# Row maxima of attention turned by VectorE instead of by TensorE, and added as shifts that cross the row tiles

## What was changed

The maxima of a visit now stand in four neighbouring columns of a 32-wide block. VectorE transposes this in blocks of 32 x 32, which leaves the rows of queries cut into four groups of 32 partitions, and multiplies by a 0/1 mask so that both 64-row halves of the array can be used. Each half of the array then holds the maxima of 64 of each 128 queries, for both heads. So a batch's shift takes two pairs of matmuls instead of one: one pair "crossed" (a row half writes the bank of the other head), which now opens the accumulation ahead of `score_keys`, and one uncrossed behind it. The multiplication by the identity on TensorE and ScalarE's copy of its result are gone. In their place ScalarE copies the key sums to SBUF, and VectorE inverts them there in two halves, the second one visit later. In the opening of an attention the low parts of K1 and Q1 come later on VectorE.

```diff
-            def turn_maxima(n, c, to):
-                pe.wait_ge(maxed, step_n(n, 2 * c + 2))
-                for s in range(seq_tiles):
-                    m = nc.tensor.matmul(to[0:head_dim + 2, s * P:(s + 1) * P],
-                                         neg_wide[:, s, :], ident_r[:], start=True, stop=True, skip_group_check=True)
-                m.then_inc(rows_turned, 1)
-
-            def shift(n, b):
-                for hh in range(2):
-                    to = score_t_of(b, hh).rearrange("p (k q) -> p k q", q=seq)
-                    rows = max_rows[heads_of(hh), None, :].broadcast_to([head_dim, seq_tiles, seq])
-                    m = nc.tensor.matmul(to, pick[heads_of(hh), b % 2, :], rows,
-                                         start=False, stop=True, skip_group_check=True)
-                m.then_inc(shifted, 1)
+            def shift(n, b, crossed):
+                to = [score_t_of(b, hh).rearrange("p (k s a q) -> p k s (a q)", k=seq_tiles, s=seq_tiles, a=2)
+                      for hh in range(2)]
+                for rows in range(2):
+                    hh = 1 - rows if crossed else rows
+                    at = heads_of(rows)
+                    moving = max_rows[at].rearrange("p s a q -> p s (a q)")
+                    m = nc.tensor.matmul(to[hh][:, :, :, 64 * rows:64 * (rows + 1)], pick[at, (b % 2) * 2 + hh, :],
+                                         moving[:, None].broadcast_to([head_dim, seq_tiles, seq_tiles, 64]),
+                                         start=crossed, stop=not crossed, skip_group_check=True)
+                m.then_inc(crossing_done if crossed else shifted, 1)
...
             def score_visit(n, c, after, values=None):
...
+                pe.wait_ge(rows_out, visit_n(n, c) + 1)
                 if opening:
-                    pe.wait_ge(qk_lo_out, proj_n(n, 4))
-                    turn_maxima(n, c, pv_bank)
                     for j in (v_chunks - 4, v_chunks - 3):
                         pe.wait_ge(*v_out_by(values, j))
+                    pe.wait_ge(qk_lo_out, proj_n(n, 2))
+                else:
+                    pe.wait_ge(exped, step_n(n, 2 * c))
+                    pe.wait_ge(qk_lo_out, proj_n(n, 2 * c + (4 if after is not None else 2)))
+                if values is None:
+                    pe.wait_ge(sums_out, visit_n(n, c) - 1)
+                shift(n, 2 * c, True)
+                if not opening:
+                    shift(n, 2 * c + 1, True)
+                if not late and after is not None:
+                    score_rows(*after)
+                pe.wait_ge(crossing_done, step_n(n, 2 * c) + 1)
                 score_keys(n, 2 * c)
...
+                shift(n, 2 * c, False)
+                if late:
+                    score_rows(*after)
+                pe.wait_ge(crossing_done, step_n(n, 2 * c) + 2)
                 score_keys(n, 2 * c + 1)
-                shift(n, 2 * c + 1)
+                shift(n, 2 * c + 1, False)
...
-            def maxima_out(n, c, turned):
-                act.wait_ge(rows_turned, visit_n(n, c) + 1)
-                nc.scalar.activation(max_rows[0:head_dim + 2, :], turned[0:head_dim + 2, 0:seq],
-                                     ACT.Copy).then_inc(rows_out, 1)
+            def copy_sums(n, c, sums=score_t_bank[2], first=False):
+                v = visit_n(n, c)
+                act.wait_ge(sum_made, v + 1)
+                if not first:
+                    act.wait_ge(inverted, v * 2)
+                nc.scalar.activation(sums_sb[:], sums[:, 0:2 * P], ACT.Copy).then_inc(sums_out, 1)
...
+            def turn_maxima(n, c):
                 v = visit_n(n, c)
-                dve.wait_ge(sum_made, v + 1)
-                if reused:
+                dve.wait_ge(maxed, step_n(n, 2 * c + 2))
+                nc.vector.transpose(neg_turned[:].rearrange("p s q -> p (s q)"),
+                                    neg_wide[:].rearrange("p s q -> p (s q)")).then_inc(neg_turned_done, 1)
+                dve.wait_ge(neg_turned_done, v + 1)
+                nc.vector.tensor_tensor(max_rows[:], neg_turned[:, :, None, :].broadcast_to([P, seq_tiles, 2, 32]),
+                                        block_of[:, None, :, None].broadcast_to([P, seq_tiles, 2, 32]),
+                                        ALU.mult).then_inc(rows_out, 1)
+
+            def invert(n, c, r, reused=True):
+                v = visit_n(n, c)
+                dve.wait_ge(sums_out, v + 1)
+                if reused and r == 0:
                     dve.wait_ge(inv_spread[c], n * 64)
-                nc.vector.reciprocal(inv_rows[:, c, :], sums[:, 0:2 * P]).then_inc(inverted, 1)
-
-            def visit(n, c, projects, weighed=True, scores=True, first=False):
-                if scores:
-                    for b in (2 - 2 * c, 3 - 2 * c):
-                        maxima(n + c, b)
+                at = slice(r * P, (r + 1) * P)
+                nc.vector.reciprocal(inv_rows[:, c, at], sums_sb[:, at]).then_inc(inverted, 1)
+
+            def visit(n, c, projects=True, weighed=True, first=False):
+                sums_of = (n, 0) if c == 1 else (n - 1, 1)
+                maxima(n + c, 2 - 2 * c)
+                if not weighed:
+                    qk_low(n, K1, True)
+                    qk_low(n, Q1, True)
+                if weighed and not first:
+                    invert(n - 1, c, 1)
+                maxima(n + c, 3 - 2 * c)
+                turn_maxima(*((n, 1) if c == 0 else (n + 1, 0)))
                 if projects:
                     qk_low(n + 1, 2 * c)
                     qk_low(n + 1, 2 * c + 1)
                 if weighed:
-                    invert(*((n, 0) if c == 1 else (n - 1, 1)), reused=not first,
-                           sums=score_t_bank[2] if projects else proj_bank)
+                    invert(*sums_of, 0, reused=not first)
+                if not projects:
+                    invert(*sums_of, 1)
```

More of the change, by code:

```diff
@@ L98, in transformer_kernel @@
         v_sb = sb("v_sb", [P, tiles, inner])
-        ident_r = sb("ident_r", [P, P], F32R)
         ones = sb("ones", [P, 32])
-        pick = sb("pick", [P, 2, P], F32R)
-        neg_wide = sb("neg_wide", [P, seq_tiles, head_dim + 2], F32R)
-        max_rows = sb("max_rows", [P, seq], F32R)
+        sel = sb("sel", [P, 2, 32])
+        pick = sb("pick", [P, 4, P], F32R)
+        block_of = sb("block_of", [P, 2])
+        neg_wide = sb("neg_wide", [P, seq_tiles, 32])
+        neg_turned = sb("neg_turned", [P, seq_tiles, 32])
+        max_rows = sb("max_rows", [P, seq_tiles, 2, 32], F32R)
+        sums_sb = sb("sums_sb", [P, 2 * P])
         probs_t = sb("probs_t", [P, batches, 2, seq_tiles, seq])
@@ L148, in transformer_kernel @@
         shifted, exped, key_summed = sem("shifted"), sem("exped"), sem("key_summed")
-        rows_turned, rows_out = sem("rows_turned"), sem("rows_out")
+        neg_turned_done, rows_out = sem("neg_turned_done"), sem("rows_out")
+        sums_out, sel_made = sem("sums_out"), sem("sel_made")
+        crossing_done = sem("crossing_done")
         rows_ready = sem("rows_ready")
@@ L299, in spread_inverse @@
                 v = visit_n(n, c)
-                sp.wait_ge(inverted, v + 1)
+                sp.wait_ge(inverted, v * 2 + 2)
                 sp.wait_ge(heads_scaled, max(v, 1))
@@ L348, in _ @@
             pool.memset(neg_wide[:].bitcast(F32), 0.0).then_inc(rows_ready, 1)
-            pool.memset(max_rows[:].bitcast(F32), 0.0).then_inc(rows_ready, 1)
+            pool.memset(block_of[:], 0.0).then_inc(sel_made, 1)
             pool.wait_ge(ident_ready, 1)
[L351 to L354, removed]
+            pool.tensor_tensor(sel[:], ident[:, 0:64].rearrange("p (a j) -> p a j", j=32),
+                               ident[:, 64:128].rearrange("p (a j) -> p a j", j=32), ALU.add).then_inc(sel_made, 1)
+            pool.wait_ge(sel_made, 2)
+            for a in range(4):
+                pool.memset(block_of[32 * a:32 * (a + 1), a % 2:a % 2 + 1], 1.0).then_inc(rows_ready, 1)
+            marks = [sel[:, a, 0:4, None].broadcast_to([P, 4, P]) for a in range(2)]
+            pool.wait_ge(rows_ready, 5)
+            pool.tensor_tensor(pick[:], marks[0], marks[1], ALU.add).then_inc(rows_ready, 1)
             pool.dma_start(rows_all[:], rows.rearrange("a n -> (a n)").partition_broadcast(P)
@@ L560, in score_keys @@
                                                  k[heads_of(hh), keys], q[heads_of(hh), qs],
-                                                 start=(kt == 0 and part == 0), stop=False, skip_group_check=True)
+                                                 start=False, stop=False, skip_group_check=True)
                 return m
-            def turn_maxima(n, c, to):
-                pe.wait_ge(maxed, step_n(n, 2 * c + 2))
-                for s in range(seq_tiles):
-                    m = nc.tensor.matmul(to[0:head_dim + 2, s * P:(s + 1) * P],
```

(70 more changed lines are left out.)

## What the kernel has to compute

```
q, k, v = h @ wq, cond @ wk, cond @ wv          # 16 heads of 64
attn = softmax(einsum('bqhd,bkhd->bhqk', q, k) * 64 ** -0.5)
out  = einsum('bhqk,bkhd->bqhd', attn, v).reshape(B, Sq, 1024) @ wo + bo
x    = out + x
...
ff = a * gelu(gate, approximate=False) @ w_ff2 + b_ff2
```

## The kernel as it stood

| | before |
|---|---|
| median of 3 runs | 602.88 us (602.85 to 603.08) |
| profiled execution | 603.22 us, span 601.4 us |
| PE (matmul) busy | 581.4 us, 97% |
| DVE (VectorE) busy | 438.2 us, 73% |
| ACT (ScalarE) busy | 319.4 us, 53% |
| POOL (GpSimd) busy | 333.6 us, 55% |
| granted TensorE clock | 0.999 |
| chain that ended last | PE 91%, DVE 6%, ACT 1%, DMA 1%, issue 1% |

### Profiler output for the unedited kernel

The page is one execution under the profiler, slowest core; times in us unless marked ns, Lnnn a source line. Parts: engine busy times, 40 slices in busy tenths (PEclk is TensorE's granted clock), DMA queues, the critical chain, the costliest instruction groups (busy, mean ns, idle before and its releaser), DMA issues.

```text
span 601.4 us, 17540 instructions
## 1 busy us (share of the span) xinstructions
PE 581.4 (97%) x6877; PEld 455.9 (76%) x6877; DVE 438.2 (73%) x666; ACT 319.4 (53%) x481; POOL 333.6 (55%) x405
## 2 busy tenths in 40 slices
PE   5989999999989999999998999999998999999997
PEld 3767777779767777779877777777886777777886
DVE  6767887855777888754876888788466788878473
ACT  2656656641656656641465665665255665565242
POOL 5346766783266775684122567777624566766430
PEclk9999999999999999999999999999999999999999
DMA  5002322230002311241000132223200131121201
GB/s 193 1 3 68 84 72 62 52 110 19 1 1 64 87 47 38 48 120 27 1 2 1 32 90 68 68 58 95 58 2 1 26 82 38 36 50 40 56 1 36
DMA packets 33397, 29.10 MB, mean 48 GB/s; under 512 B 6384, under 2 KB 29936, under 8 KB 33328
## 3 DMA queue, kind: packets, MB, share of 16 engines
q1 hardware_dynamic: 32064, 27.28, 17.0%
q10 hardware_dynamic: 1184, 0.41, 0.3%
q0 software_dynamic: 80, 0.39, 0.2%
HBM read 10.76 MB, written 0.52 MB: 19 GB/s over the span
## 4 chain that ended last, share of the span: by engine, by line
PE 91%; DVE 6%; ACT 1%; DMA 1%; issue 1%
PE pv L601 18%; PE score_t L559 15%; PE score L681 10%; PE score_t L475 9%; PE score L544 7%; PE proj L475 7%; PE score_t L587 5%; PE score_t L480 5%; PE score_t L577 5%; PE proj L480 3%; DVE neg_wide L1077 2%; PE score_t L568 1%; PE proj L810 1%; PE pv L810 1%; PE score L475 1%; PE score L490 1%
## 5 line engine op out<-in xcount | busy, mean ns | idle before, releaser
L412 POOL TENSOR_TENSOR key_sum<-probs_t 128x512 f32<-128x512 f32 x128 | 163.1, 1286 | 112.5 <-ACT probs_t L880 112.5
L1077 DVE TENSOR_REDUCE neg_wide<-score 128x4 fp32r<-128x1024 f32 x128 | 154.7, 1208 | 62.9 <-PE score L544 62.9
L880 ACT ACTIVATE probs_t<-score_t 128x1024 f32<-128x1024 f32 x128 | 125.7, 1024 | 45.6 <-PE score_t L577 45.6
L601 PE MATMUL pv<-probs_t,v_sb 128*32 128x256 f32 x2048 | 122.3, 379 | 0.0
L1085 DVE RECIPROCAL inv_rows<-score_t 128x256 f32<-128x256 f32 x56 | 97.9, 1748 | 17.3 <-PE score_t L587 17.3
L891 ACT ACTIVATE heads_t<-pv 128x512 f32 (+1 forms) x64 | 38.2, 597 | 134.5 <-PE pv L601 134.5
L422 POOL TENSOR_TENSOR heads_t<-heads_t,inv_wide 128x512 f32 (+1 forms) x64 | 82.2, 1284 | 25.3 <-ACT heads_t L891 11.4
L601 PEld LDWEIGHTS pv<-probs_t,v_sb 128*32 128x32 f32 x2048 | 64.9, 110 | 33.4
L559 PE MATMUL score_t<-q_hi,k_lo 64*128 64x256 f32 x512 | 74.4, 283 | 5.5 <-DVE k_lo L1068 5.5
L559 PE MATMUL score_t<-q_hi,k_hi 64*128 64x256 f32 x512 | 73.5, 279 | 0.0
L559 PE MATMUL score_t<-q_lo,k_hi 64*128 64x256 f32 x512 | 73.3, 278 | 0.0
(11 more groups left out here) (137 smaller groups left out, 930.4 us busy)
## 6 DMA issues: line engine op xcount, KB each, us to landing
inv_wide<-inv_rows SPq DMA_DIRECT2D x256, 64.0 KB, 2.0
wq_raw<-in_wq_dram SPq DMA_DIRECT2D x8, 256.0 KB, 3.5
wo_sb<-in_wo_dram SPq DMA_DIRECT2D x32, 64.0 KB, 2.1
wv_raw<-in_wv_self_dram SPq DMA_DIRECT2D x4, 256.0 KB, 4.3
wk_raw<-in_wk_self_dram SPq DMA_DIRECT2D x4, 256.0 KB, 4.8
w_up_raw<-in_w_up_dram SPq DMA_DIRECT2D x4, 256.0 KB, 2.9
wv_raw<-in_wv_cross_dram SPq DMA_DIRECT2D x4, 192.0 KB, 2.6
wk_raw<-in_wk_cross_dram SPq DMA_DIRECT2D x4, 192.0 KB, 2.8
```

The lines of the kernel that those rows point to most:

```text
L412: pool.tensor_tensor(key_sum[:, b], p[:, :, 0, :], p[:, :, 1, :], ALU.add).then_inc(key_summed, 1)
L601: m = nc.tensor.matmul(pv_bank[32 * j:32 * (j + 1), r * seq:(r + 1) * seq], v_sb[:, b * seq_tiles + kt, at:at + 32], probs_t[:, b, hh, kt, :],
L880: nc.scalar.activation(probs_t[:, b].rearrange("p h k q -> p (h k q)"), score_t[:, (b % 2) * 1024:(b % 2 + 1) * 1024], ACT.Exp).then_inc(e ...
L1077: nc.vector.tensor_reduce(to, score[:].rearrange("p (h s k) -> p h s k", h=2, k=seq), AX.X, ALU.max, negate=True).then_inc(maxed, 1)
```

## On the chip

The kernel now needs 2.4% more time.

The changed kernel takes 616.89 us (median of 4 runs, 615.9 to 618.81) against 602.87 us: ratio 1.0236, 95% interval 1.021 to 1.0262. It is slower by 14 us.

A forecast was written before the change was run, and what follows sets the result against it. TensorE, busy 97% of the span, was taken as the bound. Saving 13.4 us, returning 1 us and 1.6 us, and gaining 2 to 3 us in openings gave net about 13 us: 590 us, 8 times in 10 585 to 598 us.

The forecast's parts named there:

- VectorE must keep up: VectorE, each visit: 5.55 us of work plus perhaps 0.5 us makes 6.1 us against a 6.36 us period, margin 0.26 us.
- The side I called the strongest: VectorE, before k's low part: 0.6 us extra makes the period 6.65 us, kernel about 608 us; slower by over 0.2%: 0.08.
- The turn's slot: TensorE, each visit: removing the identity multiplication saves 0.21 us, 13.4 us over 64 visits.
- The shift: TensorE: two pairs of 256 columns cost 0.24 us against 0.23 us for one of 512; 1 us back over 128 times.
- The openings: Four attention openings: less waiting for VectorE before first scores, as two low parts move behind; gain 2 to 3 us.
- Sums to SBUF, reciprocal in halves, the later inverses: ScalarE's sums copy replaces its maxima copy; VectorE reciprocals 1.75 us per visit; inverses reach GpSimd some 2 us later, about when needed.

## Review

### Why the prediction was wrong

The prediction was 590 us (585 to 598), faster; measured was 616.89 us against 602.87 us, slower.

**The main cause.** The mask operation on VectorE, which reads and writes SBUF, is held while GpSimd runs its 1.28 us additions of the key sums: it takes 0.29 us alone and up to 1.35 us beside them, ending 0.15 us after the addition. That happened to 29 of 64 masks. The low part of k stands behind the mask on VectorE and lets TensorE start the next visit, so about 1.05 us of delay became 0.57 us of TensorE waiting (visits of 7.05 us instead of 6.48, 21 of the 48 in the loops). With one wait added that moves GpSimd's second key sum behind the mask, and every instruction of the other engines left as it was, the kernel took 598.42 us against 603.22 us for the kernel before: 18.5 us less than the change, and a single mask held. With the mask on ScalarE and GpSimd's order unchanged it took 600.48 us. With the transpose and the mask added to the kernel before (603.07 us) as idle work it took 612.01 us, and with two transposes 602.94 us.

This agrees with the Trainium skill, SBUF — State Buffer, "SBUF: two separate sides", where VectorE and GpSimd share one pair of ports as an exclusive lock held for the whole instruction, taken by a VectorE operation in a two-port mode, or by one with two SBUF inputs against a GpSimd operation that reads SBUF. The trace agrees: the mask has two SBUF inputs, the key sum reads SBUF, and all 29 held masks ended 0.15 us behind the addition. The Trainium skill, VectorE: DVE Perf Modes, "The perf-mode tier table", gives fp32 `tensor_scalar` in SBUF a rate of 2x and says that it has all modes. A two-port mode would explain why the mask with one tensor input and a factor per partition was held too (1.41 us a pair; 624.45 us for the kernel). That it ran in that mode no run here shows.

**The granted clock has a small part in it.** The executions of the changed kernel ran at 0.989 to 0.994, those of the kernel before at 0.999 to 1.0. The profiled execution has three stretches of 3.41 us at half clock, each 0.4 to 1.5 us behind a wait of TensorE of 2.0 us for the low part of k in the opening of an attention. There the mask was held as well; the kernel before waits 1.4 us at these places and has no such stretch. One costs 0.84 us, by two equal distances with and without it (42.93 and 42.09 us), so three cost an estimated 2.5 of the 14 us. With the masks free, three of four executions ran at 0.999 to 1.0. So the lower clock came with the holds, but the waits of 1.5 us that are left were also followed by two stretches in the fourth execution.

**The step that failed: "VectorE must keep up".** It added up busy times, 5.55 us and perhaps 0.5 us more, and compared the sum with the period, 6.36 us. The sum was right (transpose 0.24 us, mask 0.29 us, reciprocals 1.88 instead of 1.75 us, together 0.66 us), and the margin was enough for it: with the holds gone VectorE keeps up. What it lacked was that an operation's time depends on what another engine does at that moment. The side I called the strongest, "the new operations cost 0.6 us more than I take", with visits of 6.65 us and 608 us for the kernel, had the right path. But it supposed more work in every visit, and what happened was a hold of about 1.05 us in some of them; that the loops' visits came to 6.72 us on average, near its 6.65, is luck, and I gave it little weight.

The hold was to be seen in the trace of the kernel before. The timeline of VectorE and GpSimd there, in a layer norm, which is the stage where VectorE works on SBUF alone:

```profile
142.52 1.27 POOL L422 TENSOR_TENSOR heads_t<-heads_t,inv_wide 128x512 f32<-128x512 f32 x1 [3.82 <-ACT heads_t L891]
142.66 1.15 DVE L1015 SCALAR_TENSOR_TENSOR half_root<-newton,half_root 128x4 f32<-128x4 f32 x1
143.73 0.15 DVE L1015 SCALAR_TENSOR_TENSOR rstd<-newton,rstd 128x4 f32<-128x4 f32 x1
```

Four elements per partition take 1.15 us beside GpSimd's 1.27 us multiplication and 0.15 us right behind it. In the visits of the old kernel each VectorE operation had its input in PSUM, so nothing there met GpSimd this way. The change brought the first one that did.

**The turn's slot, mis-sized.** The turn is the multiplication by the identity that left TensorE. I took 93.43 - 93.22 = 0.21 us from the start of its matmuls to the start of the key sums' and removed all of it. The projection's last matmul starts at 92.99 us there, so the key sums started 0.44 us behind it. The same two in the changed kernel:

```profile
95.56 0.39 PE L489 MATMUL score_t<-h_lo,wp_hi 128*128 128x512 f32 x1
95.88 0.32 PE L592 MATMUL score_t<-key_sum,ones 128*32 128x128 f32 x4
```

They lie 95.88 - 95.56 = 0.32 us apart. Without the turn, the step from the 128-row projection to the 32-column key sums takes 0.09 us longer than the step to the turn did. So an undisturbed visit went from 6.57 to 6.48 us, by 0.09 to 0.12 us and not by 0.21. Over 64 visits that is about 6 to 8 us and not 13.4 us; with the key sum held back, all distances between visits inside the attentions together fell from 378.3 to 373.4 us, by 4.9 us. This is most of why even that kernel stands at 598.42 us and not at 590.

**The shift, right.** I took the split of one shift into two pairs of matmuls to cost almost nothing. Pairs of 256 columns follow each other every 0.12 us, as forecast, and the shifts of a visit with its first rough scores did not take longer: 0.34 + 0.23 + 0.12 + 0.12 us now, 0.34 + 0.23 + 0.24 us before.

**The openings, part right.** I forecast a gain of 2 to 3 us from the low parts of K1 and Q1 that move behind the maxima. With the key sum held back, putting them ahead again made the kernel 3.5 us slower (601.9 against 598.42 us). About 1.7 us of this is an estimate for two more stretches at half clock, which leaves about 2 us for the order. But the openings as a whole did not get shorter: with the key sum held back, the distances inside the attentions gain 4.9 us, and in the executions at full clock the span is 601.4 - 596.6 = 4.8 us shorter, no more. So what the move gives is lost again outside the loops; I read it as due to the longer chain through transpose, mask and crossed shift there, but that was not tried.

**Sums to SBUF, reciprocal in halves, the later inverses: free.** All of it is in the kernel of 598.42 us too. GpSimd waits longer for the inverses (45.3 us in all in the changed kernel), but TensorE never waits for it in the loops.

### What to carry to other kernels

Before moving work to VectorE, ask not only whether its busy time fits but what GpSimd runs at that moment: the mask of 0.29 us, which reads and writes only SBUF, took as long as GpSimd's addition had left, up to 1.35 us. Operations with an operand in PSUM, transposes and reciprocals were not held here, and ScalarE was not. Where an operation was, one wait that orders the two engines was enough. In a trace, compare the minimum and the maximum of a group of equal instructions: 1.15 us beside 0.16 us in a small operation of the layer norm was the warning here.

When a matmul is taken out, its price is the change in the distance between its neighbours (0.44 to 0.32 us here), not the distance to the next one (0.21 us).

When TensorE's waits grow, look at its granted clock: what seems to be the cost of a wait can hold stretches at half clock behind it.

### What the runs showed of the hardware that was not expected

- A held VectorE operation is not slowed in proportion to the overlap. All 29 held masks ended 0.15 us after GpSimd's addition (103.78 against 103.63 us), whether they had started 0.08 us into it (1.34 us long) or 0.49 us (0.94 us long), and each is visible as one long instruction. Between two GpSimd additions back to back it can slip through: with the mask as idle work in the kernel before it took 0.26 us where it started 1.19 us after the first of two key sums, while in the changed kernel it took 1.34 us where it started 1.34 us after the first. The boundary is narrow: the mask with one tensor input was held for 1.39 us where it started 1.20 us after the first.
- A `tensor_scalar` with one fp32 tensor input was held as well (up to 1.39 us for 128x64, 0.25 us alone), while STREAM_TRANSPOSE (0.24 us) and RECIPROCAL (886 to 954 ns over 128 instances) from SBUF to SBUF were not.
- TensorE's granted clock fell to half for 3.41 us, 0.4 to 1.5 us behind a wait of 2.0 us, in three of the four openings of the changed kernel, and not behind the waits of 1.4 us of the kernel before. One such stretch cost 0.84 us.
